# Three loops of an eight-core attention and feed-forward kernel, written in a staggered order

**Profile.** One profiled execution on the slowest core, in us unless ns is written; L12 is line 12 of the kernel. 1 busy time (PEld: TensorE's weight loads), 2 busy tenths in 40 slices (PEclk: granted clock), 3 DMA queues, 4 the chain that ended last, 5 costly groups with the idle time before them and its releaser, 6 DMA issues.

```text
span 3496.9 us, 23771 instructions; the slowest of 8 cores (3475.4 to 3496.9 us)
## 1 busy us (share of the span) xinstructions
PE 1590.3 (45%) x7404; PEld 756.2 (22%) x7406; DVE 1511.8 (43%) x1818; ACT 603.3 (17%) x1007; POOL 61.1 (2%) x80
## 2 busy tenths in 40 slices
PE   1446656666565656116554616543622332323232
PEld 1332222222222222002222302221201111111111
DVE  2444444444444444113423313545344545454545
ACT  1113333333333333100000000000000000000000
POOL 0000000000000000100000000000000000000000
PEclk8557888989888898658677758777856666666666
DMA  6221121121212121681222151343221010101100
GB/s 109 85 73 25 26 34 26 28 33 28 34 26 35 26 33 20 110 172 49 96 96 86 58 72 60 127 138 128 84 88 48 30 43 33 39 35 37 37 36 36
DMA packets 141959, 208.24 MB, mean 60 GB/s; under 512 B 86021, under 2 KB 118789, under 8 KB 126985
## 3 DMA queue, kind: packets, MB, share of 16 engines
q1 hardware_dynamic: 66506, 170.01, 14.9%
q0 software_dynamic: 75328, 36.71, 9.0%
HBM read 184.66 MB, written 58.74 MB: 70 GB/s over the span
## 4 chain that ended last, share of the span: by engine, by line
DVE 38%; PE 28%; DMA 12%; ACT 10%; issue 6%; another core or an unknown queue 3%; SPq 1%; DVEq 1%; ACTq 0%; POOLq 0%
PE OP L676 9%; PE YP L837 7%; PE VP L381 5%; DMA KCH<-kern 5%; DVE SCH L420 5%; DMA X2C<-x_sc 3%; DVE SCG L427 3%; DVE SCQ L423 3%; DVE SCKV L414 3%; ACT SCGQ L433 2%; ACT SCA L408 2%; ACT SCF L410 2%; ACT SCF L404 2%; PE VP L347 1%
## 5 line engine op out<-in xcount | busy, mean ns | idle before, releaser
L381 PE MATMUL VP<-XNT,WVS 128*128 128x512 bf16 x2048 | 540.8, 424 | 212.2 <-DVE AKV L362 212.2
L676 PE MATMUL OP<-WO,GWG 128*128 128x512 bf16 x2048 | 477.8, 398 | 174.0 <-DVE XT L708 127.0
L381 PEld LDWEIGHTS VP<-XNT,WVS 128*128 128x128 bf16 x2048 | 216.2, 107 | 507.1 <-issue 325.1
L814 PE MATMUL TRP<-IDT,XQB 128*128 128x128 bf16 x256 | 29.8, 309 | 604.2 <-DVE XQB L808 604.2
L676 PEld LDWEIGHTS OP<-WO,GWG 128*128 128x128 bf16 x2048 | 208.0, 102 | 440.5 <-issue 221.4
L414 DVE TENSOR_TENSOR SCKV<-SCF,VP 128x512 f32<-128x512 f32 x128 | 88.0, 687 | 492.7 <-ACT SCF L410 418.6
L837 PE MATMUL YP<-KQ,XQT 128*128 128x512 bf16 x1024 | 252.4, 413 | 17.6 <-DVE XQT L823 17.6
L689 ACT ACTIVATE KCH<-ATN 128x2048 f32<-128x2048 f32 x16 | 30.6, 1910 | 1013.7 <-DVE ATN L683 1013.7
L531 PE MATMUL TRP<-IDT,KCB 128*128 128x128 bf16 x256 | 29.8, 309 | 328.7 <-DVE KCB L518 328.7
L814 PEld LDWEIGHTS TRP<-IDT,XQB 128*128 128x128 bf16 x256 | 26.0, 143 | 611.6 <-issue 611.6
L433 ACT ACTIVATE SCGQ<-SCG 128x512 bf16<-128x512 f32 x128 | 80.6, 630 | 430.7 <-DVE SCG L427 430.7
(11 more groups left out here) (151 smaller groups left out, 2025.2 us busy)
## 6 DMA issues: line engine op xcount, KB each, us to landing
KCH<-kern SPq DMA_DIRECT2D x32, 1024.0 KB, 6.7
XP<-x SPq DMA_DIRECT2D x16, 1024.0 KB, 5.0
WVS<-wv POOLq DMA_DIRECT2D x32, 512.0 KB, 8.5
gw_sc<-GWS SPq DMA_DIRECT2D x128, 128.0 KB, 1.7
GWG<-gw_sc SPq DMA_DIRECT2D x4, 4096.0 KB, 28.0
WO<-wo POOLq DMA_DIRECT2D x32, 512.0 KB, 28.7
XT<-x SPq DMA_DIRECT2D x16, 1024.0 KB, 6.9
x_sc<-XT SPq DMA_DIRECT2D x16, 1024.0 KB, 4.7
```

What stands on the lines that cost most here:

```text
L381: tok_v = sch.op("PE", lambda e, ke=ke, cc=cc, g=g, r=r: e.matmul(VP[r][:], WVS[cc % 2][:, ke * 128:(ke + 1) * 128], XNT[:, ke * T + g * 5 ...
L676: tok_mm = sch.op("PE", lambda e, eh=eh, cc=cc, sub=sub, tl=tl, rop=rop: e.matmul(OP[rop][:, sub * 512:(sub + 1) * 512], GWG[:, cc * 512 + ...
```

**Timings so far.**

| | us |
|---|---|
| time, median of 2 runs (3499.28 to 3502.39) | 3500.83 |
| the profiled execution's time | 3498.45 |
| its span, the slowest of 8 cores | 3496.9 |
| TensorE busy | 1590.3 |
| VectorE busy | 1511.8 |
| ScalarE busy | 603.3 |

**Reference program.**

```python
def attn(x):                       # x is layer-normalised
    q = silu(x @ Wq1 @ Wq2)
    f = sigmoid(x @ Wk1 @ Wk2); a = sigmoid(f); k = 1 - a
    h = scan(a, k * (x @ Wv))      # h_t = a_t h_(t-1) + k_t v_t, along the sequence
    out = q * h
    out = out * rsqrt(mean(out * out) + 1e-6) * norm_w
    return out @ Wo
def ffn(x):                        # x is layer-normalised
    y = relu(quant(x) @ quant(kernel) + quant(bias))   # 8-bit fake quantisation
    return quant(y)
x = x + layernorm(attn(layernorm(x)))
x = x + layernorm(ffn(layernorm(x)))
```

**Modification.** Three loops are reordered; phase B is not touched.
- Norm loop: the statistics of tile k are listed before the rest of tile k-1; the normalised tile (XNB) has two buffers.
- Scan loop: ScalarE squares the gated output of step i-1 (SCGQ) after the four activations of step i, where it squared that of step i there; TensorE adds up the squares of step i-2, where it took i-1.
- Feed-forward loop: turn k lists the front of tile k, then the back of tile k-2, then transposes and matmuls of tile k-1. X2C has three buffers, XQB and XQT two, and the back has its own buffer LNY and its own statistics columns.

```diff
 norm loop
+            for k in range(NTS + 3):
+                if k < NTS + 2:
+                    p_stats(k)
+                if k >= 1:
+                    p_finish(k - 1)
 scan loop
-                    if i > 0:
-                        gp = (i - 1) % G
-                        ccp = (i - 1) // G
-                        tok_ssqmm[i - 1] = sch.op("PE", lambda e, gp=gp, ccp=ccp: e.matmul(
+                    if i > 1:
+                        gp = (i - 2) % G
+                        ccp = (i - 2) // G
+                        tok_ssqmm[i - 2] = sch.op("PE", lambda e, gp=gp, ccp=ccp: e.matmul(
                             SQG[gp][:], ONE[:], SCGQ[gp % 2][:],
                             start=(ccp == 0), stop=(ccp == NCC - 1)),
-                            deps=[tok_gsq[i - 1], tok_one], inc=True)
+                            deps=[tok_gsq[i - 2], tok_one], inc=True)
...
-                    tgsq = sch.op("ACT", lambda e, r=r: e.activation(
-                        SCGQ[r][:], SCG[r][:], AF.Square),
-                        deps=[tg, tok_ssqmm.get(i - 2)], inc=True)
-                    tok_gsq[i] = tgsq
+                    if i > 0:
+                        rp = ((i - 1) % G) % 2
+                        tok_gsq[i - 1] = sch.op("ACT", lambda e, rp=rp: e.activation(
+                            SCGQ[rp][:], SCG[rp][:], AF.Square),
+                            deps=[tok_tg[i - 1], tok_ssqmm.get(i - 3)], inc=True)
 feed-forward loop
+            tx = sch.op("SP", lambda e, ts=ts, r3=r3: e.dma_start(
+                out=X2C[r3][:], in_=x2_sc.ap()[ts]), deps=[last_x2_reader[r3]], inc=True)
...
+        for k in range(NTS + 2):
+            if k < NTS:
+                emit_prep(k)
+            if k >= 2:
+                prev_out_dma = emit_epi(k - 2)
+            if 1 <= k <= NTS:
+                emit_compute(k - 1)
```

More of the change, by code:

```diff
@@ L178, in build_program @@
             WK1 = esP.enter_context(nc.sbuf_tensor("WK1", [128, KE * HD], BF16))
-            XNB = esP.enter_context(nc.sbuf_tensor("XNB", [128, E], BF16))
+            XNB = [esP.enter_context(nc.sbuf_tensor(f"XNB{i}", [128, E], BF16)) for i in range(2)]
             PSS = esP.enter_context(nc.sbuf_tensor("PSS", [128, NTS + 2], F32))
@@ L209, in build_program @@
             prev_ev = [None, None]
-            prev_tp_last = None
+            prev_tp_last = [None, None]
             prev_qev = None
@@ L215, in build_program, with p_stats @@
             tok_lptb_done = None
-            for ts in range(NTS + 2):
+            stat_toks = {}
+            def p_stats(ts):
+                nonlocal prev_ln_tok
                 r = ts % 2
                 bnd = ts >= NTS
[L219 to L222, removed]
+                src_ = (x_d[ts * 128:(ts + 1) * 128, :] if not bnd
+                        else xb_d[(ts - NTS) * 128:(ts - NTS + 1) * 128, :])
+                tok_x = sch.op("SP", lambda e, src_=src_, r=r: e.dma_start(
+                    out=XP[r][:], in_=src_), deps=[last_xp_reader[r]], inc=True)
                 tok_sq = sch.op("ACT", lambda e, r=r, ts=ts: e.activation(
-                    XNB[:], XP[r][:], AF.Square, accum_out=PSS[:, ts:ts + 1]),
-                    deps=[tok_x, prev_tp_last], inc=True)
+                    XNB[r][:], XP[r][:], AF.Square, accum_out=PSS[:, ts:ts + 1]),
+                    deps=[tok_x, prev_tp_last[r]], inc=True)
                 sch.op("DVE", lambda e, r=r, ts=ts: e.tensor_reduce(
@@ L241, in build_program, with p_finish @@
                     RSS[:, ts:ts + 1], RSS[:, ts:ts + 1], AF.Exp, scale=-0.5), inc=True)
+                stat_toks[ts] = (tok_sq, tok_rs)
+            def p_finish(ts):
+                nonlocal prev_qev, prev_lev, tok_lptb_done
+                r = ts % 2
+                bnd = ts >= NTS
+                tok_sq, tok_rs = stat_toks[ts]
                 tok_xn = sch.op("DVE", lambda e, r=r, ts=ts: e.tensor_scalar(
-                    XNB[:], XP[r][:], NMS[:, ts:ts + 1], RSS[:, ts:ts + 1],
+                    XNB[r][:], XP[r][:], NMS[:, ts:ts + 1], RSS[:, ts:ts + 1],
                     ALU.add, ALU.mult), deps=[tok_sq, tok_rs], inc=True)
@@ L249, in build_program @@
                         ke = half * 8 + j
-                        t = sch.op("PE", lambda e, ke=ke, half=half, j=j: e.transpose(
+                        t = sch.op("PE", lambda e, ke=ke, half=half, j=j, r=r: e.transpose(
                             TRP[half][:, j * 128:(j + 1) * 128],
-                            XNB[:, ke * 128:(ke + 1) * 128], IDT[:]),
+                            XNB[r][:, ke * 128:(ke + 1) * 128], IDT[:]),
                             deps=([tok_xn, tok_idt, prev_ev[half]] if j == 0 else []),
@@ L256, in build_program @@
                             tok_tp[half] = t
-                prev_tp_last = tok_tp[1]
+                prev_tp_last[r] = tok_tp[1]
                 evs = []
@@ L271, in build_program @@
                 if bnd:
-                    last_bnd_ev += evs
+                    last_bnd_ev.extend(evs)
                 if not bnd:
@@ L294, in build_program @@
                 else:
-                    tb = ts - NTS
+                    tb_ = ts - NTS
                     tl_mm = None
                     for ke in range(KE):
-                        tl_mm = sch.op("PE", lambda e, ke=ke, tb=tb: e.matmul(
+                        tl_mm = sch.op("PE", lambda e, ke=ke, tb_=tb_: e.matmul(
                             LPP[:], WK1[:, ke * 128:(ke + 1) * 128],
-                            XNTB[:, ke * NB + tb * 128: ke * NB + (tb + 1) * 128],
+                            XNTB[:, ke * NB + tb_ * 128: ke * NB + (tb_ + 1) * 128],
                             start=(ke == 0), stop=(ke == KE - 1)),
@@ L303, in build_program @@
                             inc=(ke == KE - 1))
-                    prev_lev = tok_lptb_done = sch.op("DVE", lambda e, tb=tb: e.tensor_copy(
-                        LPTB[:, tb * 128:(tb + 1) * 128], LPP[:]), deps=[tl_mm], inc=True)
+                    prev_lev = tok_lptb_done = sch.op("DVE", lambda e, tb_=tb_: e.tensor_copy(
+                        LPTB[:, tb_ * 128:(tb_ + 1) * 128], LPP[:]), deps=[tl_mm], inc=True)
+            for k in range(NTS + 3):
[3 more added lines that the diff above has]
+                    p_finish(k - 1)
             esPP.close()
@@ L330, in build_program @@
             tok_kv = {}
+            tok_tg = {}
             tok_f = {}
@@ L429, in build_program @@
                         deps=[tok_gsq.get(i - 2)], inc=True)
+                    tok_tg[i] = tg
                     tgw = sch.op("DVE", lambda e, r=r, cc=cc: e.tensor_scalar(
@@ L439, in build_program @@
             i_last = NCC * G - 1
+            rl = (i_last % G) % 2
+            tok_gsq[i_last] = sch.op("ACT", lambda e, rl=rl: e.activation(
+                SCGQ[rl][:], SCG[rl][:], AF.Square),
+                deps=[tok_tg[i_last], tok_ssqmm.get(i_last - 2)], inc=True)
+            gpp = (i_last - 1) % G
+            tok_ssqmm[i_last - 1] = sch.op("PE", lambda e, gpp=gpp: e.matmul(
+                SQG[gpp][:], ONE[:], SCGQ[gpp % 2][:], start=False, stop=True),
+                deps=[tok_gsq[i_last - 1], tok_one], inc=True)
             tok_ssq_tail = sch.op("PE", lambda e: e.matmul(
@@ L727, in build_program @@
         KQ = esC.enter_context(nc.sbuf_tensor("KQ", [128, KE * F], BF16))
-        X2C = [esC.enter_context(nc.sbuf_tensor(f"X2C{i}", [128, E], F32)) for i in range(2)]
+        X2C = [esC.enter_context(nc.sbuf_tensor(f"X2C{i}", [128, E], F32)) for i in range(3)]
         BQR = esC.enter_context(nc.sbuf_tensor("BQR", [128, F], F32))
         LNQ = esC.enter_context(nc.sbuf_tensor("LNQ", [128, E], F32))
-        XQB = esC.enter_context(nc.sbuf_tensor("XQB", [128, E], BF16))
-        XQT = esC.enter_context(nc.sbuf_tensor("XQT", [128, E], BF16))
+        LNY = esC.enter_context(nc.sbuf_tensor("LNY", [128, F], F32))
+        XQB = [esC.enter_context(nc.sbuf_tensor(f"XQB{i}", [128, E], BF16)) for i in range(2)]
+        XQT = [esC.enter_context(nc.sbuf_tensor(f"XQT{i}", [128, E], BF16)) for i in range(2)]
         Y1 = esC.enter_context(nc.sbuf_tensor("Y1", [128, F], F32))
-        CST = esC.enter_context(nc.sbuf_tensor("CST", [128, 8], F32))
+        CST = esC.enter_context(nc.sbuf_tensor("CST", [128, 16], F32))
         BQC = esC.enter_context(nc.sbuf_tensor("BQC", [1, 4], F32))
@@ L742, in build_program @@
         TRP3 = [esCP.enter_context(nc.psum_tensor(f"TRP3{i}", [128, 1024], BF16)) for i in range(2)]
+        tok_kq_each = []
         for kd in range(KE):
-            sch.op("SP", lambda e, kd=kd: e.dma_start(
-                out=KQ[:, kd * F:(kd + 1) * F], in_=kq_sc.ap()[kd]), inc=True)
+            tok_kq_each.append(sch.op("SP", lambda e, kd=kd: e.dma_start(
+                out=KQ[:, kd * F:(kd + 1) * F], in_=kq_sc.ap()[kd]), inc=True))
         tok_kq_all = sch.queue_toks("SP")
@@ L762, in build_program @@
         prev_mm2 = None
+        prev_bev = None
         for s in range(4):
```

(108 more changed lines are left out.)

**Predicted.** All three loops were taken as bounded by a chain passing from engine to engine, not by a busy one. Feed-forward 265, scan 240 and norm 10 us sum to 515 us, so 2,985 us, range 2,920 to 3,065.

**Outcome.** Change in run time: -15.7%.

The changed kernel takes 0.8433 of the time before (95% interval 0.8402 to 0.8465): medians of 2968.6 us (12 runs) and 3498.5 us (10 runs). The ratio leaves out runs in which one die (four cores) took over 1% longer than the other at a lower granted clock, which is why it lies under the quotient of the two medians, 0.8485. Of 3498.5 us, 15.67% are 548 us; 515 were forecast, as 2,985 us.

What follows compares the result with a forecast made beforehand.

Steps and rivals of the forecast that it cites:

- The two main reasons: Feed-forward loop: matmuls run under another tile's load wait and front, 265 us; scan loop: ScalarE no longer waits for SCG, 240 us.
- 240 us forecast: Scan loop: three of four steps save 1.9 us, the block's start about 1.8; together 7.5 us in 32 blocks.
- The sum: Scan loop: two steps in 9.8 us, 4.9 each against 6.82 before, so three of four steps save 1.9 us.
- the boundary activations: Scan loop, block's start: these activations come out of the 6.73 us wait, saving about 1.8 us.
- 265 us forecast: Feed-forward loop: 17.6 us saved a tile, 282 in 16, less about 17 given back by the last tiles.
- the two ends of the loop: Feed-forward loop: the last tiles have nothing to hide under and give about 17 us back.
- the load wait: Feed-forward loop: the wait stays because the back just before releases the third X2C buffer; the evictions fit in it.
- 10 us forecast: Norm loop: 0.91 us of ScalarE latency leaves each of 18 tiles, less where the later load is exposed.
- The way to end no faster: TensorE stays slow after waits; scan loop loses over 150 us, about 3,510 us; chance within 2% 0.02, slower 0.02.
- the four in its row: Scan loop: TensorE's first four matmuls after a wait, 1.87 us, 0.47 each; from this, 7.5 us a step for v matmuls.

**Why the prediction was right.**

The forecast was 2,985 us with a range of 2,920 to 3,065; the ratio of 0.8433 puts the time near 2,950. The two main reasons hold, and the sizes of their terms are off in opposite directions.

**The main cause: in two loops an engine stood still at an instruction that waits for the newest result of another engine, while work of the next step or tile stood behind it in its list; the new listing puts that work first.** No engine was busy for half of the span, so no instruction had to become faster. With the scan loop's part alone the kernel took 3218.75 us (0.9185 of the time before), with the feed-forward loop's part alone 3251.80 us (0.9277); together these are 15.38% of the 15.67% that the whole change gave. VectorE's and ScalarE's busy time stayed the same; on one core the scan loop went from 1146.3 to 856.6 us and the feed-forward loop from 921.5 to 667.2.

**Scan loop: the mechanism was right, the size too small (240 us forecast, 289.7 measured on one core).** The prediction said that the square of the gated output, waiting 3.36 us for it, stood ahead of the next step's first sigmoid on ScalarE. Before the change that sigmoid began 0.10 us after the square ended (1012.12 + 0.63 to 1012.85), although the gate matmul that it reads had been over since 1010.13:
```profile
1009.75 0.38 PE L389 MATMUL LQP<-LPT,WK 128*128 128x512 bf16 x1
...
1012.85 0.60 ACT L404 ACTIVATE SCF<-LQP 128x512 f32<-128x512 f32 x1
```
The Trainium skill (TensorE: Matmul & The Clock Gate, section "Architectural detail: the array is 16× 32×32, not 1× 128×128") calls the queues of ScalarE and VectorE strict FIFO; this trace agrees, by the 2.72 us between the two, though here the program also has each instruction of these engines wait for the one before it, so that the trace cannot tell the queue from these waits. Moving only TensorE's sum of squares a step later left a step at 6.87 us and the time at 3515.09 us (ratio 1.0033): TensorE's own wait for the square was not the bound. Moving only the square, and leaving the sum where it was, made the kernel slower, 3716.65 us (ratio 1.0607): then TensorE waited 3.53 us a step for the square. Both lists carry the newest square, and the gain is there only when both let go of it.

Two sizes were off. The sum took 4.9 us for each of three steps in a block; they measured 4.10, 5.61 and 4.36, 14.07 together against 14.7. In the first of them no gate matmul waits for VectorE's result of the step before; in the second one does, for 1.35 us. And at the block's start 1.8 us were counted for the boundary activations; the start of the v matmuls did move by 1.74 us (from 9.02 to 7.28 us after the first sigmoid of the last step), but these matmuls themselves also became shorter: over the 32 blocks the 16 took 5.95 us on average before (after a wait of 6.6 us) and 5.03 after (after 3.8 us). That shortening was not in the sum, and it came with a higher granted clock, 0.94 for 0.88 over the loop.

**Feed-forward loop: right, and a little too large (265 us forecast, 254.3 measured).** The prediction said that 18.94 us of transposes, evictions and matmuls in each tile would go under the next front and its load, all but a bias add, for 17.6 us a tile. Fronts followed one another every 58.07 us before (15 intervals) and every 40.82 after (the last 12), 17.25 less; in 16 tiles that is 276, and the two ends of the loop give back 22 where 17 were counted. With all the new buffers but each tile listed whole, the kernel took 3504.99 us (ratio 0.9995): so the buffers alone do not bring the overlap, and the listing does.

**A reason that fell: the load wait.** The wait was forecast to stay because the third buffer of the residual input (X2C) is only released by the back just before. It stayed, at 5.9 us in most tiles, with the 1.49 us of evictions in the same gap as forecast. But with a fourth buffer, in a kernel with the feed-forward loop's part alone, it stayed too, at 5.92 us, and that kernel took 3252.96 us beside 3251.80 with three. The load stands behind the store of that same back in its queue and starts 0.43 us after it, as it did before the change (2911.76 and 2912.19), when its buffer had been free for about 58 us. So this term came out right by luck: the wait stayed for another reason than the one given. That the queue's order is the holder is read from the rows and not tried by itself.

**Norm loop.** 10 us forecast, 14.7 measured on one core: the 0.91 us before each of 18 normalisations went, 16.4 us together, and less of it was lost to the later load than allowed for. This loop's part was not run by itself.

**The way to end no faster did not come about.** It was that TensorE would stay at the slow pace of the matmuls after a wait, for a time of about 3,510 us. The granted clock of the scan loop rose instead, from 0.88 to 0.94, and that of the feed-forward loop from 0.65 to 0.70. The 7.5 us that it gave a step's 16 slow matmuls were also too much: the four in its row took 1.87 us as far as that view went, and all 16 of that step took 6.50.

**What to carry to other kernels.**

Where no engine is busy for half the time and each works through a list in order, look at which instruction heads a list while it waits for the newest result, and list it a step later, in every list that carries that result: here one list alone gave nothing (1.0033) or cost 6% (1.0607), both together gave 8%. An engine's wait for another engine's work on a tile is filled by listing the next tile's front ahead of the instruction that waits (0.9277 here); the extra buffers without that order gave nothing (0.9995). And look at what stands ahead of a load in its queue before giving it a buffer: here the load started 0.43 us after the store listed before it, with three buffers and with four.

**What was not expected of the hardware.**

A wait of 3.53 us in nearly every scan step, put ahead of the v matmuls by moving only the square, cost more than the wait alone: the 16 v matmuls after it took 5.30 us in half of the 128 steps and 3.61 in 34 of them, so that steps of 9.48 and of 7.79 us stand side by side, and the granted clock over 855 us of the loop was 0.81, against 0.94 with the wait removed. The slow part is not where the wait is. Weight loads of one such step in that kernel, timeline of core 1 (the first row holds five of them):
```profile
1017.42 0.96 PEld L382 LDWEIGHTS VP<-XNT,WVS 128*128 128x128 bf16 x5
1018.59 0.15 PEld L382 LDWEIGHTS VP<-XNT,WVS 128*128 128x128 bf16 x1 [0.21 <-issue]
1019.02 0.15 PEld L382 LDWEIGHTS VP<-XNT,WVS 128*128 128x128 bf16 x1 [0.28 <-issue]
...
1021.58 0.15 PEld L382 LDWEIGHTS VP<-XNT,WVS 128*128 128x128 bf16 x1 [0.28 <-issue]
1021.91 0.53 PEld L382 LDWEIGHTS VP<-XNT,WVS 128*128 128x128 bf16 x3 [0.18 <-issue]
```
The first five come in 0.96 us, at the full pace (2.4 GHz). Only from 1018.59 to 1021.58 do they come 0.43 us apart, which for matmuls of 512 columns is the 1.2 GHz level, and the last three are quick again. The granted clock was 0.50 from 1018.60 to 1021.80 and 1.00 from 1021.90 to 1023.00. So the clock fell about a microsecond after TensorE had begun to work again, and had risen before the 16 were done. The Trainium skill (TensorE: Matmul & The Clock Gate, section "Part 1: The HAM clock gate") says that half speed is the default and that activity releases it; the rows agree that speed came back while TensorE worked.

The same effect has a good side: where the change shortened TensorE's wait at the start of each block from 6.6 to 3.8 us, the v matmuls after it took 5.03 us on average instead of 5.95.
